# Four 512-column blocks, an unbranched pipeline of tile pairs, and weight splitting on ScalarE and VectorE

## The chip, the cores and the metric

The kernel runs on one core of a Trainium2 chip. The metric is the device time of one execution in microseconds; lower is better. TensorE (PE) multiplies, VectorE (DVE) and ScalarE (ACT) do elementwise work, GpSimd (POOL) does slower elementwise work, and SyncE (SP) issues the DMAs.

## What is computed

The input x is 2 batches x 1024 tokens x 256 features, with one conditioning vector of 256 per batch. Two residual layers follow each other:

```python
# layer 0: weights made per batch from the conditioning vector
c   = layernorm(cond) * gamma + beta
h   = gelu(c @ W1 + bias1)
w   = h @ W2 + bias2                      # 256 -> 256 * 8 * 4
a1, b1, a2, b2 = split(w, 4)              # each (B, 256, 8)
mid = gelu(x @ base_down + (x @ a2) @ b2.T)
x   = x + x + mid @ base_up.T + (mid @ b1) @ a1.T
# layer 1: a shared expert and the two best of four routed experts per batch
gate = softmax(((means of thirds of x) @ gate_w + gate_b) * (1 + scale) + shift)
for e in the two best: out += weight[e] * mask[e] * (gelu(x @ ew1[e] + eb1[e]) @ ew2[e] + eb2[e])
x = x + out + gelu(x @ sw1 + sb1) @ sw2 + sb2      # hidden size 1024
```

`mask[1]` is zero on the middle third of the tokens and `mask[2]` on the first third. All operands are float32. Each product is made from three float32r products: every operand is held as a rounded high part and a low remainder, and low x high, high x high and high x low are summed.

## The kernel before

Everything is transposed: features lie on the 128 partitions (two tiles, KT = 2), tokens in the free dimension. The tokens are cut into six blocks of NB = 342 columns (three thirds of 1024 tokens, two batches; neighbouring thirds share a column).

Layer 0. The low-rank factors a2, b2 and b1, a1 are folded into the base matrices, so that a batch has one effective matrix per stage (down, up). `low_rank` multiplies the hidden conditioning vector, spread into a diagonal (`h_diag`), with the W2 chunks as they land (L734); a rank, a feature tile and a side go to one of four strips of 32 output rows, the four strips in turn. `fold` (L745), and on VectorE `factors` and `effective` (L496 sum, L499 high part, L500 low part), make the effective matrices. `mid_product` and the following loop are the two products of the layer. ScalarE rounds x to `x_hi` (L356), GpSimd subtracts to `x_lo`.

Layer 1. For each expert 2 x 1024 x 256 weights land in `landing`; GpSimd alone splits them (L312 high part, L300 low part) into one of two sets, in two halves of 2048 columns, in `split_expert`. It waits until the products that use the set are done. TensorE runs `expert_up` (16 tiles of a block, through four PSUM banks) and `expert_down` of whole blocks, one behind the other. ScalarE applies Gelu to each tile of `up_ps` (L367), VectorE splits each pair of tiles (`split_pair`: L513 high, L515 low) and adds the down products into x (`add_shared` L627, `add_expert` L640 and L646). A block of a routed expert that the mask hides is skipped with branches in all engines (`unless_hidden`). Each engine runs its program in order and waits on semaphores; the order between engines is written by hand. All products go through `product`, whose three lines are L696, L697 and L698:

```python
def product(dst, w_hi, w_lo, v_hi, v_lo, start, stop):
    mm(dst, w_lo, v_hi, start=start, stop=False)
    mm(dst, w_hi, v_hi, start=False, stop=False) 
    return mm(dst, w_hi, v_lo, start=False, stop=stop)
```

Of the kernel before, what the change touches and what calls it, by code (L numbers as in the profile page):

```python
# [5 lines left out]
P = 128  # L20
B = 2
# [4 lines left out]
E = 4  # L26
TOPK = 2
HIDDEN_FROM = {0: 2, 1: 1}
H = 1024
HT = H // P  # L30
PAIRS = HT // 2
THIRD = T // 3
THIRDS = 3
NB = THIRD + 1
STEP = B * NB
COLS = THIRDS * STEP
BLOCKS = B * THIRDS
W1C = KT * H
W2C = HT * D
BIASC = HT + KT  # L40
EXPERTC = BIASC + W1C + W2C
LN_EPS = 1e-5
BANK = 512


# [4 lines left out]
C_TIMEW = C_BIAS1 + KT  # L50
C_GATEW = C_TIMEW + KT * 2 * E
C_W1 = C_GATEW + THIRDS * KT * E
SMALLC = C_W1 + KT * D

RANK_CUTS = [0, 2, 4, 6, 7, 8]
CHUNKS = len(RANK_CUTS) - 1


UP_BANKS = 4
DOWN_BANKS = 2
ACT_PAIRS = 2
SCALED = 1
MID_TILES = BLOCKS * KT
MID_PAIRS = BLOCKS


def build(nc, xT, small, gate_bias, w2, bias2, base, experts, out):
# [7 lines left out]
    with ctx:  # L77
# [8 lines left out]


        x = sb("x", [P, KT, COLS])
        x_hi = sb("x_hi", [P, KT, COLS], f32r)
        x_lo = sb("x_lo", [P, KT, COLS], f32r)  # L90
        landing = sb("landing", [P, EXPERTC])
        wa_hi = sb("wa_hi", [P, W1C + W2C], f32r)
        wa_lo = sb("wa_lo", [P, W1C + W2C], f32r)
        act_out = sb("act_out", [P, UP_BANKS, NB])
        bias_set = sb("bias_set", [P, 2, BIASC])
        par = sb("par", [P, SMALLC])
        gbias = sb("gbias", [P, 3 * E])
        ones = sb("ones", [P, P])
        diff = sb("diff", [P, KT, B])
        diff2 = sb("diff2", [P, KT, B])  # L100
# [6 lines left out]
        sums = sb("sums", [P, THIRDS, KT, B])  # L107
# [10 lines left out]
        weights = sb("weights", [P, B * TOPK])  # L118
# [4 lines left out]
        mark = ExitStack()  # L123
        sub = ExitStack()
        w2_a = sb("w2_a", [P, RANK, KT, 2 * D], stack=sub)
        sub.close()
        mid_hi = sb("mid_hi", [P, KT, COLS], f32r, stack=mark)
        mid_lo = sb("mid_lo", [P, KT, COLS], f32r, stack=mark)
        w2_b = sb("w2_b", [P, RANK, KT, 2 * D], stack=mark)
        h_diag = sb("h_diag", [P, RANK * (KT * 32 + 1)], stack=mark)  # L130
        lr_half = sb("lr_half", [64, D], stack=mark)
        lr = sb("lr", [64, 2, D], stack=mark)
        lr_left = sb("lr_left", [64, 2, B, D], stack=mark)
        b2s = sb("b2s", [64, 2 * D + B], stack=mark)
        base_w = sb("base_w", [P, 2, KT, D], stack=mark)
        eff = sb("eff", [P, B, KT, D], stack=mark)
        eff_hi = [sb(f"eff_hi{s}", [P, B, KT, D], f32r, stack=mark) for s in range(2)]
        eff_lo = [sb(f"eff_lo{s}", [P, B, KT, D], f32r, stack=mark) for s in range(2)]
        mark.close()

        wb_hi = sb("wb_hi", [P, W1C + W2C], f32r)
        wb_lo = sb("wb_lo", [P, W1C + W2C], f32r)
        h_hi = sb("h_hi", [P, 2, HT, NB], f32r)
        h_lo = sb("h_lo", [P, 2, HT, NB], f32r)
        wbias = sb("wbias", [P, KT])

        sets = [(wa_hi, wa_lo), (wb_hi, wb_lo)]
        SET_A, SET_B = 0, 1

        up_ps = pb("up_ps", [P, UP_BANKS, BANK])  # L150
        down_ps = pb("down_ps", [P, DOWN_BANKS, KT, BANK])

        SUM_PS = up_ps[:, 0, 0:B]
        VAR_PS = up_ps[:, 0, B:2 * B]
        HC_PS = up_ps[:, 1, 0:KT * B]
        MOD_PS = up_ps[:, 2, 0:B * 2 * E]
        GATE_PS = down_ps[:, 0, 0, 0:B * E]
        LR_PS = down_ps[:, 0, 1, 0:D]
        EFF_PS = [down_ps[:, 1, b, :] for b in range(B)]


        s_small = sem("small_loaded")
        s_w2 = [sem(f"w2_loaded{c}") for c in range(2 * CHUNKS)]
        s_aux = sem("factor_bias_loaded")
        s_base = [sem(f"base_loaded{s}") for s in range(2)]
        s_x = [sem(f"x_loaded{t}") for t in range(THIRDS)]
        s_w1land = sem("first_weights_landed")
        s_w2land = sem("second_weights_landed")
# [3 lines left out]
        s_diag0 = sem("diag_cleared")  # L172
        s_pe_small = sem("small_product_done")
        s_dve = sem("dve_step_done")
        s_act_small = sem("act_small_done")
        s_diag = sem("diag_ready")
        s_lr = sem("lowrank_product_done")
        s_lr_ready = sem("lowrank_ready")
        s_effps = sem("effective_product_done")
        s_eff = sem("effective_weights_ready")  # L180
        s_xhi = sem("x_hi_written")
        s_xsplit = sem("x_split")

        s_up = sem("up_product_done")
        s_gelu = sem("gelu_done")
        s_hi = sem("hi_written")
        s_split = sem("pair_split")
        s_down = sem("down_product_done")
        s_evac = sem("down_bank_free")
        s_x1hi = sem("layer0_hi_written")  # L190
        s_x1lo = sem("layer0_lo_written")
# [5 lines left out]
        s_wset = sem("weight_set_ready")  # L197
        s_pool = sem("pool_step_done")
        s_wbias = sem("weighted_bias_ready")
        s_acc = sem("bias_added")  # L200
# [3 lines left out]
        def col(b, t):  # L204

            return t * STEP + b * NB

        def down_done(blocks, tiles=0):

            return blocks * KT + tiles  # L210

        def down_left(blocks, tiles=0):

            return blocks * KT + (KT * DOWN_BANKS + tiles)

        def slot_order():

            return [(s, t, s * THIRDS + t) for s in range(TOPK) for t in range(THIRDS)]

        def chosen(eng, b):  # L220

            return [eng.value_load(top_int[0:1, ds(b, 1), s:s + 1], min_val=0, max_val=E - 1)  # L222
                    for s in range(TOPK)]

        def unless_hidden(eng, expert, t, work, skip):


            if t not in HIDDEN_FROM:
                work()
            else:  # L230
                with eng.If(expert != HIDDEN_FROM[t]):
                    work()
                with eng.Else():
                    skip()


        @block.sync
        def _(sp):
            sp.dma_start(par[:, :], small).then_inc(s_small, 16)
            sp.dma_start(gbias[:, :], gate_bias.partition_broadcast(P)).then_inc(s_small, 16)  # L240

            def load_w2(dst, stage, c):
                r = slice(RANK_CUTS[c], RANK_CUTS[c + 1])
                sp.dma_start(dst[:, r, :, :], w2[stage, :, r, :, :]).then_inc(  # L244
                    s_w2[CHUNKS * stage + c], 16)
            def load_x(t):
                n = slice(t * STEP, (t + 1) * STEP)
                sp.dma_start(x[:, :, n], xT[:, :, n]).then_inc(s_x[t], 16)

            def load_base(stage):  # L250
                sp.dma_start(base_w[:, stage, :, :], base[:, stage, :, :]).then_inc(s_base[stage], 16)

            for c in range(CHUNKS):
                load_w2(w2_a, 0, c)
                if c == 0:
                    sp.dma_start(b2s[:, :], bias2).then_inc(s_aux, 16)
            load_x(0)
            load_base(0)
# [672 lines left out]
```

## Time and profile before

| | |
|---|---|
| median of 3 runs | 352.57 us (349.61 to 353.47) |
| span of the profiled execution | 351.5 us |
| TensorE busy | 314.1 us, 89% |
| VectorE busy | 200.8 us, 57% |
| ScalarE busy | 98.7 us, 28% |
| GpSimd busy | 73.9 us, 21% |
| first expert product starts | 67.34 us |
| DMA moved | 24.26 MB |

The busy time of TensorE is a union of overlapping records: each product's record is longer than the step from its start to the next start. The price of a product is the step. The granted clock is given as a share of 2.4 GHz; its lower level is 1.2 GHz. The profiled span is that of one execution, the median that of three.

### The profile page before, as it was taken

To read this page: it belongs to the slowest core of one execution; us is meant where nothing else is said; L and a number is where in the kernel's file an instruction comes from. 1 tells how busy PE (TensorE), PEld (TensorE's weight loads), DVE (VectorE), ACT (ScalarE), POOL (GpSimd) and SP (SyncE) were. 2 spreads that over 40 slices of the span, in tenths; PEclk is the share of its full clock that TensorE was granted. 3 is DMA by queue.
4 is the path that set the end of the run, shared out by engine and by line. 5 is a ranking of instruction groups with operands and counts; after the bars stand their busy time and mean duration, and the time that the engine had idled before them with its cause. 6 is when DMAs were issued, how large, how long until landed. Compare 5 with 4: busy or idle time off the path is not lost.

```text
span 351.5 us, 5562 instructions
## 1 busy us (share of the span) xinstructions
PE 314.1 (89%) x1952; PEld 302.6 (86%) x1953; DVE 200.8 (57%) x288; ACT 98.7 (28%) x192; POOL 73.9 (21%) x45
## 2 busy tenths in 40 slices
PE   2967866999997999999679999999998599999994
PEld 2537656999997999999679999999998599999994
DVE  1166798787358415722984537399528854454171
ACT  4132442556024304501141404214102323140130
POOL 1043693000192000003910000490019300000000
PEclk9987987999998999999969999999999699999999
DMA  7999300000606000000060000007010000000101
GB/s 194 390 417 408 133 2 1 1 2 0 226 15 239 2 0 0 0 0 1 0 240 1 3 0 2 1 2 279 5 70 7 0 0 0 0 0 0 40 28 52
DMA packets 6095, 24.26 MB, mean 69 GB/s; under 512 B 768, under 2 KB 2304, under 8 KB 4032
## 3 DMA queue, kind: packets, MB, share of 16 engines
q1 hardware_dynamic: 6080, 24.05, 18.4%
q8 instruction: 10, 0.16, 0.2%
q14 instruction: 5, 0.04, 0.0%
HBM read 21.95 MB, written 2.10 MB: 68 GB/s over the span
## 4 chain that ended last, share of the span: by engine, by line
PE 74%; DVE 13%; issue 4%; DMA 4%; SPq 1%; DVEq 1%; ACT 1%; ACTq 0%
PE down_ps L696 13%; PE down_ps L698 13%; PE down_ps L697 13%; PE up_ps L696 11%; PE up_ps L697 11%; PE up_ps L698 11%; DVE h_lo L515 4%; DMA w_a<-w 4%; DVE eff_lo L500 3%; DVE h_hi L513 2%; DVE eff_hi L499 2%; ACT act_out L367 1%; DVEq L222 1%; SPq L244 1%; DVE eff L496 1%
## 5 line engine op out<-in xcount | busy, mean ns | idle before, releaser
L367 ACT ACTIVATE act_out<-up_ps,bias 128x342 f32<-128x342 f32 x136 | 72.7, 546 | 194.1 <-PE up_ps L698 156.6
L515 DVE TENSOR_TENSOR h_lo<-act_out,h_hi 128x684 fp32r<-128x684 f32 x68 | 83.7, 1231 | 2.3
L513 DVE CAST h_hi<-act_out 128x684 fp32r<-128x684 f32 x68 | 41.9, 615 | 39.9 <-ACT act_out L367 39.4
L696 PE MATMUL up_ps<-x_hi,wa_lo 128*128 (+1 forms) x176 | 57.1, 325 | 2.3 <-ACT act_out L367 2.3
L696 PE MATMUL down_ps<-h_hi,wa_lo 128*128 128x342 f32 x176 | 56.5, 321 | 0.9 <-issue 0.6
L697 PE MATMUL up_ps<-x_hi,wa_hi 128*128 (+1 forms) x176 | 56.7, 322 | 0.0
L698 PE MATMUL up_ps<-x_lo,wa_hi 128*128 (+1 forms) x176 | 56.5, 321 | 0.0
L698 PE MATMUL down_ps<-h_lo,wa_hi 128*128 128x342 f32 x176 | 56.2, 319 | 0.0
L697 PE MATMUL down_ps<-h_hi,wa_hi 128*128 128x342 f32 x176 | 56.1, 319 | 0.0
L696 PE MATMUL up_ps<-x_hi,wb_lo 128*128 x96 | 33.5, 348 | 10.6 <-ACT act_out L367 10.6
L320 POOL TENSOR_SCALAR bias<-landing 128x10 f32<-128x10 f32 x5 | 1.5, 299 | 169.8 <-DVE x L646 73.1
L646 DVE SCALAR_TENSOR_TENSOR x<-down_ps,weights,x 128x342 f32 x22 | 12.5, 574 | 43.1 <-PE down_ps L698 42.9
L696 PEld LDWEIGHTS up_ps<-x_hi,wa_lo 128*128 128x128 f32 x176 | 33.7, 192 | 2.6 <-issue 2.6
L696 PEld LDWEIGHTS down_ps<-h_hi,wa_lo 128*128 128x128 f32 x176 | 33.1, 188 | 1.5 <-issue 0.8
L697 PEld LDWEIGHTS up_ps<-x_hi,wa_hi 128*128 128x128 f32 x176 | 33.8, 192 | 0.0
L698 PEld LDWEIGHTS up_ps<-x_lo,wa_hi 128*128 128x128 f32 x176 | 33.7, 191 | 0.0
L697 PEld LDWEIGHTS down_ps<-h_hi,wa_hi 128*128 128x128 f32 x176 | 33.3, 189 | 0.0
L698 PEld LDWEIGHTS down_ps<-h_lo,wa_hi 128*128 128x128 f32 x176 | 33.2, 188 | 0.0
L697 PE MATMUL up_ps<-x_hi,wb_hi 128*128 x96 | 32.8, 341 | 0.0
L698 PE MATMUL up_ps<-x_lo,wb_hi 128*128 x96 | 32.6, 339 | 0.0
L696 PE MATMUL down_ps<-h_hi,wb_lo 128*128 128x342 f32 x96 | 30.7, 320 | 0.0
L698 PE MATMUL down_ps<-h_lo,wb_hi 128*128 128x342 f32 x96 | 30.6, 319 | 0.0
(117 smaller groups left out, 432.3 us busy)
## 6 DMA issues: line engine op xcount, KB each, us to landing
landing<-experts SPq DMA_DIRECT2D x5, 1029.0 KB, 5.0
landing<-experts SPq DMA_DIRECT2D x5, 1024.0 KB, 7.0
w_a<-w SPq DMA_DIRECT2D x3, 1024.0 KB, 10.3
w_b<-w SPq DMA_DIRECT2D x3, 1024.0 KB, 18.6
x<-xT SPq DMA_DIRECT2D x3, 684.0 KB, 16.7
yT<-x SPq DMA_DIRECT2D x12, 171.0 KB, 3.9
w_a<-w SPq DMA_DIRECT2D x2, 512.0 KB, 12.6
w_b<-w SPq DMA_DIRECT2D x2, 512.0 KB, 17.5
```

What stands on the lines that cost most here:

```text
L222: return [eng.value_load(top_int[0:1, ds(b, 1), s:s + 1], min_val=0, max_val=E - 1) for s in range(TOPK)]
L244: sp.dma_start(dst[:, r, :, :], w2[stage, :, r, :, :]).then_inc(s_w2[CHUNKS * stage + c], 16)
L367: nc.scalar.activation(act_out[:, ht % UP_BANKS, :], up_ps[:, ht % UP_BANKS, 0:NB], func, **bias).then_inc(s_gelu, 1)
L496: step(v.tensor_tensor(eff[:, b, :, :], EFF_PS[b].rearrange("p (k n) -> p k n", k=KT), base_w[:, stage, :, :], ALU.add))
L499: step(v.tensor_copy(eff_hi[stage][:, b, :, :], eff[:, b, :, :]))
L500: v.tensor_tensor(eff_lo[stage][:, b, :, :], eff[:, b, :, :], eff_hi[stage][:, b, :, :].bitcast(fp32), ALU.subtract).then_inc(s_eff, 1)
L513: v.tensor_copy(hi, src).then_inc(s_hi, 1)
L515: v.tensor_tensor(lo, src, hi.bitcast(fp32), ALU.subtract).then_inc(s_split, 1)
L646: v.scalar_tensor_tensor(x[:, k, ds(c, NB)], down_ps[:, parity, k, 0:NB], weight, x[:, k, ds(c, NB)], ALU.mult, ALU.add).then_inc(s_evac, 1)
L696: mm(dst, w_lo, v_hi, start=start, stop=False)
L697: mm(dst, w_hi, v_hi, start=False, stop=False)
L698: return mm(dst, w_hi, v_lo, start=False, stop=stop)
```

## The change

1. The tokens are cut into four blocks of 512 columns (two batches, two halves). The third boundaries fall inside blocks, so results are added in two pieces (`PARTS`) with a weight and a bias per third; a hidden third has weight zero, and its product is made all the same. No branch is left.
2. The expert part is one list of 12 block visits (4 of the shared expert, then 2 batches x 2 slots x 2 halves) with four steps each. A step makes two up tiles; the down products of the same two tiles follow two steps later. The down products accumulate over the four steps of a visit.
3. An expert's weights are cut into four pieces of 1024 columns, each with the up and down weights of one tile pair. ScalarE makes the high part and VectorE the low part, at fixed places in their programs. GpSimd only sets constants.
4. VectorE makes `x_lo`. Expert biases are selected by one-hot products from a table.
5. The prologue: statistics with `bn_stats` on VectorE instead of products with ones, tables loaded ahead on ScalarE, W2 in eight chunks, a and b sides apart, strips chosen by rank (`r % 4`), biases added by a product, effective matrices made in halves, another DMA order.

Cut to what matters:

```diff
-            pe.wait_ge(s_small, 32)
-            pe.wait_ge(s_const, 1)
-            for k in range(KT):
-                last = mm(SUM_PS, ones[:, :], cond[:, k, :], start=k == 0, stop=k == KT - 1)
...
-                    for r in range(RANK_CUTS[c], RANK_CUTS[c + 1]):
-                        for k in range(KT):
-                            for side in range(2):
-                                row = 32 * (2 * k + side)
-                                last = mm(LR_PS[row:row + 32, :], h_diag[:, at:at + 32],
-                                          w2_sb[:, r, k, side * D:(side + 1) * D],
-                                          start=r == 0, stop=r == RANK - 1)
+            def rank_rows(dst, rows_sb, r, k, part):
+                quad = 32 * (r % 4)
+                at = r * KT * 32 + k * 32
+                return mm(dst[quad:quad + 32, :], h_diag[:, at:at + 32], rows_sb[:, part, :],
+                          start=False, stop=True, skip_group_check=True)
+            def rank_side_a(stage, c):
+                pe.wait_ge(s_w2[stage][c], 16)
+                for r in range(4 * c, 4 * c + 4):
+                    for k in range(KT):
+                        last = rank_rows(LRA_PS, rows_sb, r, k, (r - 4 * c) * KT + k)
...
+            rank_side_a(0, 0)
+            pe.wait_ge(s_modprod, 1)
...
+            rank_side_a(0, 1)
+            rank_side_b(0, 0)
+            fold(0, 0)
+            rank_side_b(0, 1)
+            fold(0, 1)
+            pe.wait_ge(s_lrb_sb, KT)
+            rank_bias(1)
...
+            for blk in range(BLOCKS - 1):
+                mid_tiles(blk)
+            pe.wait_ge(s_lra_sb, 1)
+            rank_side_a(1, 0)
+            rank_side_a(1, 1)
+            rank_side_b(1, 0)
+            fold(1, 0)
+            rank_side_b(1, 1)
+            fold(1, 1)
+            mid_tiles(BLOCKS - 1)
+            for blk in range(BLOCKS):
+                mid_down(blk)
```

SyncE:

```diff
+            load_w2(0, 0)
+            load_w2(0, 1)
+            load_base(0)
+            load_w2(0, 2)
+            load_x(0)
+            load_w2(0, 3)
+            load_x(1)
+            load_x(2)
             for c in range(CHUNKS):
+                load_w2(1, c)
+            sp.wait_ge(s_eff, KT * B)
             load_base(1)
+            load_x(3)
+            for q in range(PAIRS):
+                sp.dma_start(landing[:, q, :], experts[E, :, q, :]).then_inc(s_land[q], 16)
...
+                for q in range(PAIRS):
+                    sp.wait_ge(s_wlo, (unit - 1) * PAIRS + q + 1)
+                    sp.dma_start(landing[:, q, :], src[:, q, :]).then_inc(s_land[q], 16)
```

GpSimd loses both splits:

```diff
-            def subtract(lo, src, hi, done):
-                nc.gpsimd.tensor_tensor(lo, src, hi.bitcast(fp32), ALU.subtract).then_inc(done, 1)
...
-                split(hi[:, 0:W1C], lo[:, 0:W1C], landing[:, BIASC:BIASC + W1C], s_wset)
```

ScalarE:

```diff
+            def weight_hi(unit, q):
+                act.wait_ge(s_land[q], 16 * (unit + 1))
+                if unit >= 2:
+                    act.wait_ge(s_dn, free_after(unit, q) + 1)
+                a.activation(wset(unit, q)[0], landing[:, q, :], ACT.Identity).then_inc(s_whi, 1)
+            x1_half(0)
+            weight_hi(0, 0)
+            x1_half(1)
+            x1_half(2)
+            weight_hi(0, 1)
+            x1_half(3)
+            for g in range(STEPS):
+                gelu_pair(MID_PAIRS + g, ACT.Gelu_apprx_tanh, expert_bias)
+                if g < 2:
+                    weight_hi(0, 2 + g)
+                if g == 5:
+                    act.wait_ge(s_shift, 1)
+                    a.activation(probs[:, :, :], z[:, :, :], ACT.Exp).then_inc(s_exp, 1)
+                    a.preload_act_table(ACT.Gelu_apprx_tanh)
...
+                        if g == split_at(u, p):
+                            weight_hi(u, p)
```

VectorE:

```diff
+            def weight_lo(unit, q):
+                dve.wait_ge(s_whi, unit * PAIRS + q + 1)
+                hi, lo = wset(unit, q)
+                v.tensor_tensor(lo, landing[:, q, :], hi.bitcast(fp32),
+                                ALU.subtract).then_inc(s_wlo, 1)
...
+            rank_b(1, 0)
+            effective(1, 0, 0)
+            effective(1, 0, 1)
+            x_rest(3, 0)
+            rank_b(1, 1)
+            effective(1, 1, 0)
+            effective(1, 1, 1)
+            mid_split(BLOCKS - 1)
+            layer0_result(0)
+            weight_lo(0, 0)
+            layer0_result(1)
+            x_rest(0, 1)
+            layer0_result(2)
+            weight_lo(0, 1)
+            layer0_result(3)
...
+            for g in range(STEPS):
+                if g >= RING:
+                    dve.wait_ge(s_dn, g - RING + 1)
+                split_pair(MID_PAIRS + g, h_hi[:, g % RING, :, :], h_lo[:, g % RING, :, :])
+                if g < 2:
+                    weight_lo(0, 2 + g)
+                if 2 <= g < 5:
+                    x_rest(g - 1, 1)
+                if g == 4:
+                    dve.wait_ge(s_xhi, 2 * BLOCKS)
+                    aggregate()
+                if g == 5:
+                    route_logits()
...
+                    if g == max(n * PAIRS + PAIRS - 1 + LAG, 9 + n):
+                        result(n)
```

TensorE:

```diff
+            def expert_up(g):
+                n, q = divmod(g, PAIRS)
+                unit, blk = VISITS[n]
+                if g < BLOCKS * PAIRS and q == 0:
+                    pe.wait_ge(s_xlo, BLOCKS + blk + 1)
+                pe.wait_ge(s_wlo, unit * PAIRS + q + 1)
+                for j in range(2):
+                    tile = MID_TILES + 2 * g + j
+                    pe.wait_ge(s_gelu, tile - 3)
...
+            def expert_down(g):
+                pe.wait_ge(s_split, MID_PAIRS + g + 1)
+                for dt in range(KT):
+                    if q == 0:
+                        pe.wait_ge(s_evac, tile - 3)
...
+            for g in range(STEPS + LAG):
+                if g == 5:
+                    pe.wait_ge(s_gprod, 1)
+                    pe.wait_ge(s_evac, MID_TILES)
...
+                if g == PAIRS + LAG:
+                    pe.wait_ge(s_shift, 1)
+                if g < STEPS:
+                    expert_up(g)
+                if g >= LAG:
+                    expert_down(g - LAG)
```

## Rows read from the trace of the kernel before

**Rows 1.** Busy time of each engine, from the page (share of the span, instructions)

```profile
PE 314.1 (89%) x1952; PEld 302.6 (86%) x1953; DVE 200.8 (57%) x288; ACT 98.7 (28%) x192; POOL 73.9 (21%) x45
```

**Rows 2.** Timeline of TensorE and its weight loads: start us, duration us, line, idle before

```profile
149.55 0.32 PE L697 MATMUL down_ps<-h_hi,wa_hi 128*128 128x342 f32 x1
...
155.97 0.32 PE L696 MATMUL down_ps<-h_hi,wa_lo 128*128 128x342 f32 x1
...
108.75 0.65 PE L696 MATMUL up_ps<-x_hi,wa_lo 128*128 x1 [2.33 <-ACT act_out L367]
...
276.74 0.29 PEld L696 LDWEIGHTS up_ps<-x_hi,wb_lo 128*128 128x128 f32 x1 [4.57 <-ACT act_out L367]
...
277.19 0.33 PEld L698 LDWEIGHTS up_ps<-x_lo,wb_hi 128*128 128x128 f32 x1
...
282.04 0.33 PEld L697 LDWEIGHTS up_ps<-x_hi,wb_hi 128*128 128x128 f32 x1
```

**Rows 3.** Costliest groups of the page, and the gate sums' instructions by line (ns min/median/max)

```profile
L696 PE MATMUL up_ps<-x_hi,wa_lo 128*128 (+1 forms) x176 | 57.1, 325 | 2.3 <-ACT act_out L367 2.3
...
L696 PE MATMUL up_ps<-x_hi,wb_lo 128*128 x96 | 33.5, 348 | 10.6 <-ACT act_out L367 10.6
...
L830 PE MATMUL down_ps<-gate_prod,ones x12: 172/256/256, 74.9 to 76.0; 128*128 128x8 f32 x12
```

**Rows 4.** Table of windows: stretch, length, busy us of PE, PEld, DVE, ACT, POOL; clock; DMA

```profile
67.34:346.90 279.56, 265.66 (x1646) 263.59 (x1644) 160.03 (x238) 77.36 (x147) 49.42 (x20) 0.97 0.10 37
...
5.30:18.10 12.80, 9.85 (x75) 6.11 (x75) 2.18 (x12) 2.96 (x5) 0.00 (x0) 1.00 0.99 376
...
268.00:276.70 8.70, 3.44 (x21) 2.89 (x19) 8.63 (x5) 1.54 (x4) 7.22 (x3) 0.95 0.00 0
```

**Rows 5.** Timeline of VectorE and GpSimd while a weight half is split

```profile
103.59 4.36 DVE L515 TENSOR_TENSOR h_lo<-act_out,h_hi 128x684 fp32r<-128x684 f32 x1
...
107.87 0.50 DVE L513 CAST h_hi<-act_out 128x684 fp32r<-128x684 f32 x1
108.41 0.87 DVE L515 TENSOR_TENSOR h_lo<-act_out,h_hi 128x684 fp32r<-128x684 f32 x1
...
103.27 3.95 POOL L300 TENSOR_TENSOR wb_lo<-landing,wb_hi 128x2048 fp32r<-128x2048 f32 x1
```

**Rows 6.** Timeline of VectorE, the effective weights of layer 0

```profile
24.29 0.69 DVE L500 TENSOR_TENSOR eff_lo<-eff,eff_hi 128x512 fp32r<-128x512 f32 x1
...
45.04 0.43 DVE L499 CAST eff_hi<-eff 128x512 fp32r<-128x512 f32 x1
```

**Rows 7.** Timeline of TensorE: rank products, first bulk product, and the rank products' records by line

```profile
11.76 3.64 PE L734 MATMUL down_ps<-w_a,h_diag 128*32 128x256 f32 x32
...
18.15 0.64 PE L734 MATMUL down_ps<-w_a,h_diag 128*32 128x256 f32 x8 [0.66 <-DMA w_a<-w]
...
29.89 0.55 PE L696 MATMUL up_ps<-x_hi,eff_lo 128*128 x1 [1.83 <-DVE eff_lo L500]
...
37.27 2.80 PE L734 MATMUL down_ps<-w_b,h_diag 128*32 128x256 f32 x48
...
L734 PE MATMUL down_ps<-w_a,h_diag x64: 379/634/637, 11.8 to 18.4; 128*32 128x256 f32 x64
```

**Rows 8.** Durations of the other operations: results, x halves, Gelu

```profile
37.73 1.43 ACT L356 ACTIVATE x_hi<-x 128x684 fp32r<-128x684 f32 x2
...
57.74 0.49 ACT L393 ACTIVATE x_hi<-x  x1 [7.27 <-DVE x L532]
59.31 0.87 DVE L532 SCALAR_TENSOR_TENSOR x<-x,down_ps 128x684 f32<-128x684 f32 x1 [1.03 <-PE down_ps L698]
...
154.89 0.57 DVE L627 SCALAR_TENSOR_TENSOR x<-down_ps,bias,x 128x342 f32 x1 [4.71 <-PE down_ps L698]
...
L367 ACT ACTIVATE act_out<-up_ps,bias 128x342 f32<-128x342 f32 x136 | 72.7, 546 | 194.1 <-PE up_ps L698 156.6
```

**Rows 9.** Timeline, the last product

```profile
346.73 0.32 PE L698 MATMUL down_ps<-h_lo,wa_hi 128*128 128x342 f32 x1
```

More of the change, by code:

```diff
@@ L196, in build, with wset, free_after, split_at @@
         s_route = sem("routing_ready")
[L197 to L200, printed above, removed]
+        s_biases = sem("expert_biases_ready")
+        s_whi = sem("weight_hi_ready")
+        s_wlo = sem("weight_lo_ready")
         block = ctx.enter_context(nc.Block())
[L204 to L234, printed above, removed]
+        def wset(unit, q):
+            hi, lo = sets[unit % 2]
+            return hi[:, q, :], lo[:, q, :]
+        def free_after(unit, q):
+            return max(i for i, (u, _) in enumerate(VISITS) if u == unit - 2) * PAIRS + q
+        def split_at(unit, q):
+            return 10 + q if unit == 1 else free_after(unit, q) + LAG + 1
         @block.sync
@@ new lines, in _ @@
+            dve.wait_ge(s_small, 16)
+            for b in range(B):
+                at = C_CROW + b * D
+                last = v.bn_stats(stats[:, b, :], par[:, at:at + D])
+            step(last)
+            for b in range(B):
+                last = v.bn_aggr(moments[:, b, :], stats[:, b, :])
+            last.then_inc(s_var, 1)
+            cond = par[:, C_COND:C_COND + KT * B].rearrange("p (k b) -> p k b", k=KT)
+            dve.wait_ge(s_var, 1)
+            step(v.tensor_tensor(cnorm[:, :, :], cond, over_k(moments[:, :, 0]), ALU.subtract))
@@ L549, in _ @@
-            result(0, [1])
-            result_lo(0)
-            with dve.Fori(1, THIRDS) as i:
-                result(i)
-                result_lo(i)
-            x5 = x[:, :, :].rearrange("p k (t b n) -> p t k b n", b=B, t=THIRDS)
-            step(v.tensor_tensor(sums[:, 0:2, :, :], sums[:, 0:2, :, :], x5[:, 0:2, :, :, NB - 1],
-                                 ALU.subtract))
-            head, wrist, proprio = (sums[:, t, :, :] for t in range(THIRDS))
-            v.tensor_tensor(aggs[:, 2, :, :], wrist, proprio, ALU.add)
@@ new lines, in fold @@
+            def fold(stage, lh):
+                pe.wait_ge(s_lra_sb, stage + 1)
+                pe.wait_ge(s_lrb_sb, KT * stage + lh + 1)
+                for b in range(B):
+                    for k in range(KT):
+                        at = k * D + lh * P
+                        last = mm(EFF_PS[b][:, at:at + P], lr_a[:, b, k * P:(k + 1) * P],
+                                  lr_b[:, lh * P:(lh + 1) * P], start=True, stop=True)
+                    last.then_inc(s_fold, 1)
+            pe.wait_ge(s_aux, 16)
@@ new lines, with expert @@
+    base = np.stack([rows(a["L0_cond_base_down"]).reshape(P, KT, D),
+                     rows(a["L0_cond_base_up"].T).reshape(P, KT, D)])
+    def expert(w1_, w2_):
+        up = w1_.reshape(KT, P, PAIRS, 2 * P).transpose(1, 2, 0, 3).reshape(P, PAIRS, -1)
+        down = w2_.reshape(PAIRS, 2, P, D).transpose(2, 0, 1, 3).reshape(P, PAIRS, -1)
+        return np.concatenate([up, down], axis=2)
+    experts = np.stack([expert(a["L1_cond_ew1"][e], a["L1_cond_ew2"][e]) for e in range(E)]
+                       + [expert(a["L1_cond_sw1"], a["L1_cond_sw2"])])
```

1000 lines of the change are left out of this document (456 added, 544 removed).

## The prediction

> **What bounds the kernel now.** The page first: TensorE is busy 89% of the span, VectorE 57%, ScalarE 28%, GpSimd 21% [rows 1]. So the first question is what one product costs, the second where TensorE waits. A stretch at full clock gives the price: 42 products start between 149.55 and 155.97, 41 steps of 156.6 ns [rows 2]. At 2.4 GHz, 342 columns are 142.5 ns, so 14 ns come on top. From 277.19 to 282.04 the granted clock is at its lower level: 17 steps of 285 ns, and 342 columns at 1.2 GHz are exactly that, the 14 ns are gone [rows 2].
>
> Experts run from 67.34 to 346.9. They are 17 blocks (one of 18 is skipped, as the counts 176 and 96 of a line add up to 272 = 17 x 16 [rows 3]) of 96 products: 1632 x 156.6 = 255.6 us. The stretch is 279.6 long [rows 4]; the gate sums take 1.2 [rows 3]; 22.8 us are neither. The table of windows and the timeline show where: there are three pauses, one of 2.3 us before 108.75 [rows 2], two of 5.3, of which 268 to 276.7 is shown (3.44 busy of 8.70) [rows 4], and after each the clock stays at its lower level for a while (from 276.74 past 282.04, [rows 2]).
>
> The timeline gives the cause: while GpSimd writes a weight half (3.8 to 4.0 us), VectorE's subtraction of 684 elements takes 4.36 us, and 0.87 as soon as GpSimd is done [rows 5]. TensorE waits for ScalarE's Gelu, that for VectorE to free its tile. There are ten such weight halves, two of them in the first layer, where VectorE makes the effective weights of the down products (a quiet subtraction of 512 elements is 0.69 [rows 6]).
>
> **The change, part by part.** *Products.* Nothing is skipped now: 12 visits (4 shared, 8 routed) x 96 = 1152 products of 512 columns, 5.6% more columns than 17 x 342. The trace has no 512-column product. Bounds: no extra at all above 512/2.4, 213; the extra proportional to columns, 156.6 x 512/342 = 234.4. I take a fixed extra, 213.3 + 14 = 227.3 ns, because at the lower clock the extra vanishes, as a fixed step that hides behind the longer stream would. 1152 x 0.2273 = 261.8 us, 6.2 more than now. Each ns of this price is worth 1.25 us (96 first-layer products included).
>
> The Trainium skill, "TensorE: Matmul & The Clock Gate", section "Back-to-back issue gap", gives N/2.4 + 2.5 ns at full clock. By it the 342-column step would be 145; the trace has 156.6 and disagrees. For 512 the page gives 216.
>
> *Start.* Until 18.15 TensorE waits for the last chunk of the first factor weights [rows 7]; the load of 376 GB/s [rows 4] puts the same chunk at 18.7 to 20.5 now (5.6 MB, x tiles before it). LayerNorm statistics leave TensorE; I let the first rank product start at 10.5 (11.76 now, [rows 7]). But the rank products change order. Now a rank's four products go to four strips of 32 output rows, one after another: two records a product, 32 records of 634 ns fit in 3.64 us (0.23 us a product); from 37.27, at full clock, 48 of 379 fit in 2.80 (0.12) [rows 7]. So four run at once, and a round takes (3.64 - 0.634)/7 = 0.43 us, half of that at full clock. After, two successive products share a strip. Bounds for a group of 8 (256 wide) or 16 (128 wide): still packed, 1.8 us at the low clock and 0.95 at full; no overlap, 16 records x 0.43 = 6.8, and 3.4. I take pairs in series with the next strip overlapping, 3.4 and 1.75. Stage 0: 10.5, group 13.9, modulation 14.9, groups 18.3 and 21.7, copy and fold 23.2, group 26.6, copy, half fold and three VectorE steps (1.2) 28.7; first up product 29.0 (29.89 for the bulk now, [rows 7]). 36 products, 8.2, plus 1.7 of low clock: 38.9. Stage 1 at full clock: three groups 44.1, copy and fold 45.1, fourth 46.9, but VectorE is at two effective halves and an x remainder till 48.4, copy and fold 49.4, block 3's 12 products 52.1, first down block 54.8. Call that M. Weights and x land by about 38, ahead of their use. Three further blocks end at M + 8.2 = 63.0; 1 us of low clock makes 64.0, against 67.34. With packed strips it is 57.6, with serial ones 82.
>
> *VectorE and ScalarE.* GpSimd keeps its memsets only, so all durations are the quiet ones. From pairs of rows: subtraction of 1024 elements 1.23, cast 0.70 (0.87 and 0.50 at 684, 0.69 and 0.43 at 512), result 0.72 (0.57 at 342, 0.87 at 684), Gelu 0.68 (0.55 at 342), x half 0.85 a tile in two pieces (0.49 for one of 342), ScalarE weight piece 0.98 (1.43 for two of 684) [rows 5, 6, 8]. A step of the pipeline is 24 products, 5.46 us. VectorE's worst has split 1.93, weight remainder 1.23 and result 2.0 = 5.2: it fits; ScalarE has 2.3. A down pair uses what was ready two steps earlier, so in the steady part nothing waits. Results in two thirds-pieces cost 0.2 each more and are covered; uncovered they would be 12 x 0.4 = 5 us. Output DMAs and the four pieces of each expert are issued by SP over 20 us ahead; they are hidden. VectorE's ring wait (four pairs) holds the splits behind it, but the down it waits for ended a step before.
>
> *The turn between layers* is new and costs. ScalarE and VectorE now own weight pieces, x halves and results in one program order. From M: results 0 end 1.44, x halves 2.42, weight piece 0 high 3.40 and low 4.63, results 1 6.07, x remainder 7.30 (TensorE wants it at 8.2, good). Results 2 8.74, ScalarE halves 9.72, piece 1 high 10.70, low 11.93: TensorE wants it at 10.91, stall 1.0. Results 3 13.37, halves 14.35, Gelu pair 0 15.71, split 17.64, piece 2 low 18.87: TensorE had ended pair 1 at 14.66, stall 4.2. At step 5 the gate sums wait for the aggregate: pair 4 is up at 32.5, Gelu 33.2, split 35.1, remainder 36.35, six small steps of 0.2 make 37.5, TensorE came at 35.25: 2.3. Step 6 waits for the logits: 0.9. Sum 8.4. Two of these are as long as the pauses of now: after 4.57 idle the low clock lasted 5.6 us, which costs half of it, 2.8 [rows 2]; for the shorter one I estimate 1.7. Together 4.5. Bounds: 0 and 20. The 22.8 us of now go away with GpSimd's copies and the branches. After the first six steps nothing is late.
>
> *End.* From the last product to the end 4.6 now [rows 9]; the last result in two pieces and a transfer of 256 KB instead of 171 make it 5.1.
>
> Sum: 64.0 + 261.8 + 1.2 + 8.4 + 4.5 + 5.1 = 345.0, against 67.3 + 255.6 + 1.2 + 22.8 + 4.6 = 351.5. That is -6.5. The median of the runs is 352.57, 1.1 over the profiled span; 352.57 - 6.5 = 346.
>
> **Rivals.** *Cheap wide product:* the 14 ns are not paid by a longer product. For: they vanish at 285 ns, so a weight load or an issue that takes some 157 ns beside every product would do it. Against: the gate sums load 128x128 weights every 0.1 us [rows 3]. Then 1248 x 11.6 ns less: 346 - 14 = 332. The Trainium skill's gap rule ("TensorE: Matmul & The Clock Gate", "Back-to-back issue gap") would end there as well.
> *Proportional product:* the array takes 2.18 columns per ns at full clock. For: 156.6 is not 145. Then +8.9: 355. The wider product buys nothing and the 5.6% more columns are paid. It is slower than before from 232.5 ns on.
> *Serial strips:* rank products of one strip block all that follow. For: the order does put them together. Against: the records overlap freely now. Place: before the first mid product and before block 3. +18: 364. It decides from about 4.5 us a group at the low clock instead of 3.4.
> *Copies hidden anyway or little gained* is inside the range: if the turn costs nothing, 333; if it costs 20, 353.
>
> **Numbers.** Forecast (product 222 to 231 ns, strips and turn about as summed, 340 to 352) 0.47; cheap product 0.22; proportional 0.20; serial strips 0.11. About 1% is what a measurement of this kernel can tell from no change: under 349.0 is faster, over 356.1 slower. Forecast gives 0.80 of its share to faster, 0.17 to same; cheap all to faster; proportional 0.05, 0.55 and 0.40; serial strips almost all slower. Faster 0.61, same 0.20, slower 0.19. Eight in ten: the cheap case's centre less a little, 331, to 358 above the proportional one.
>
> **What would show it.** In the stretch at full clock, start to start of the up products: 227, or 216, or 234. First 512-column product near 29 and experts' first at 64; the records of the rank products, 32 in 3.4 us at the low clock. VectorE's subtraction of 1024 near 1.23 everywhere, GpSimd under 1%. TensorE's waits: a piece's remainder (about 4 us), the gate products (about 2), then none. Wrong would be: waits inside the steady part, VectorE over 5.5 us a step, or a start later than 70.

## The result and the profile after

| | before | after |
|---|---|---|
| median | 351.47 us (4 runs, 349.61 to 353.47) | 338.29 us (4 runs, 336.26 to 339.41) |
| span of the profiled execution | 351.5 us | 337.6 us |
| first expert product | 67.34 us | 60.13 us |
| TensorE busy | 89% | 94% |
| VectorE busy | 57% | 52% |
| GpSimd busy | 21% | 0% |

The ratio is 0.961, with a 95% interval of 0.954 to 0.967: 13.2 us less where the forecast was 6.5 less. Executions of one kernel fall into a faster and a slower group, so ratios, and the medians of the last two sections of experiments, are those of the faster group alone. The changed kernel's page, busy time, granted clock and the costliest groups:

```profile
PE 316.0 (94%) x1504; PEld 256.5 (76%) x1504; DVE 174.4 (52%) x271; ACT 112.0 (33%) x176; POOL 1.4 (0%) x22
...
PEclk9999999979989999999999999999999999999999
...
L318 ACT ACTIVATE act_out<-up_ps,bias_sel 128x512 f32<-128x512 f32 x64 | 44.1, 689 | 118.6 <-PE up_ps L661 118.6
L466 DVE TENSOR_TENSOR h_lo<-act_out,h_hi 128x1024 fp32r<-128x1024 f32 x48 | 58.8, 1225 | 1.6
```

Against [rows 3] and [rows 8], VectorE's subtraction is always quiet: 1225 ns for 1024 elements on average, where the forecast had 1.23. Beyond the turn between the layers ScalarE, and VectorE behind it, wait for TensorE and not the other way round. The lower clock is left in two of the 40 slices, those of 68 to 76 and of 93 to 101 us. The timeline of TensorE shows the four waits that are left in the expert part, by the first product after each:

```profile
63.20 0.51 PE L659 MATMUL up_ps<-x_hi,wa_lo 128*128 128x512 f32 x1 [0.18 <-DVE wa_lo L471]
...
69.81 0.50 PE L659 MATMUL up_ps<-x_hi,wa_lo 128*128 128x512 f32 x1 [3.55 <-DVE wa_lo L471]
...
90.36 1.64 PE L813 MATMUL down_ps<-gate_prod,ones 128*128 128x8 f32 x12 [2.31 <-DVE gate_prod L522]
...
100.03 0.50 PE L659 MATMUL up_ps<-x_hi,wa_lo 128*128 128x512 f32 x1 [0.99 <-DVE z L539]
```

The table of windows (columns as in [rows 4]) shows the steady part without a gap, and the clock at its lower level (granted share 0.54 and 0.52) after the two longer waits:

```profile
130.00:330.00 200.00, 200.00 (x884) 165.72 (x883) 102.48 (x126) 64.53 (x88) 0.00 (x0) 1.00 0.13 40
71.40:74.80 3.40, 3.40 (x10) 2.63 (x9) 1.36 (x2) 1.21 (x2) 0.00 (x0) 0.54 0.00 0
91.80:95.10 3.30, 3.30 (x9) 2.63 (x10) 0.00 (x0) 0.24 (x1) 0.00 (x0) 0.52 0.02 5
```

In the steady part products start 226.7 ns apart (67 steps from 129.63 to 144.82).

The profiled span term by term, in us:

| | before | forecast | after |
|---|---|---|---|
| first expert product | 67.3 | 64.0 | 60.1 |
| products of the experts | 255.6 | 261.8 | 261.2 |
| gate sums | 1.2 | 1.2 | 1.5 |
| waits and low clock | 22.8 | 8.4 + 4.5 | 7.0 + 3.2 |
| last product to the end | 4.6 | 5.1 | 3.5 |
| not placed | | | 1.1 |
| span | 351.5 | 345.0 | 337.6 |

The waits are the four above. The low clock is counted as half of the stretches 71.47 to 74.7 and 91.86 to 95.0.

### The profile page after: what moved, and what is told of

The parts are those of the page before. It is cut to its first block, busy times and chain, and to the rows that moved or that the text cites. A ratio compares the mean times of both kernels' runs of the same rounds, so it can differ in the third digit from the quotient of the medians.

```text
span 337.6 us, 3790 instructions
## 1 busy us (share of the span) xinstructions
PE 316.0 (94%) x1504; PEld 256.5 (76%) x1504; DVE 174.4 (52%) x271; ACT 112.0 (33%) x176; POOL 1.4 (0%) x22
## 4 chain that ended last, share of the span: by engine, by line
PE 82%; DVE 8%; DMA 3%; ACT 3%; issue 1%; SPq 1%; DVEq 0%
PE up_ps L659 14%; PE up_ps L661 14%; PE up_ps L660 14%; PE down_ps L659 12%; PE down_ps L660 12%; PE down_ps L661 12%; DMA w<-w 3%; DVE x_lo L458 2%; PE down_ps L697 2%; ACT x_hi L348 1%; PE down_ps L671 1%; ACT act_out L318 1%; DVE h_lo L466 1%; DVE wa_lo L471 1%; DVE x L480 1%
## 5 line engine op out<-in xcount | busy, mean ns | idle before, releaser
L464 DVE CAST h_hi<-act_out 128x1024 fp32r<-128x1024 f32 x48 | 33.3, 695 | 121.9 <-ACT act_out L318 121.9
L318 ACT ACTIVATE act_out<-up_ps,bias_sel 128x512 f32<-128x512 f32 x64 | 44.1, 689 | 118.6 <-PE up_ps L661 118.6
L466 DVE TENSOR_TENSOR h_lo<-act_out,h_hi 128x1024 fp32r<-128x1024 f32 x48 | 58.8, 1225 | 1.6
L659 PE MATMUL up_ps<-x_hi,wa_lo 128*128 128x512 f32 x128 | 51.5, 402 | 4.7 <-DVE wa_lo L471 3.7
L661 PE MATMUL up_ps<-x_lo,wa_hi 128*128 128x512 f32 x128 | 51.0, 399 | 0.0
L660 PE MATMUL up_ps<-x_hi,wa_hi 128*128 128x512 f32 x128 | 50.9, 398 | 0.0
L659 PE MATMUL down_ps<-h_hi,wa_lo 128*128 128x512 f32 x128 | 50.1, 391 | 0.0
L660 PE MATMUL down_ps<-h_hi,wa_hi 128*128 128x512 f32 x128 | 49.9, 390 | 0.0
L661 PE MATMUL down_ps<-h_lo,wa_hi 128*128 128x512 f32 x128 | 49.9, 389 | 0.0
L318 ACT ACTIVATE act_out<-up_ps,par 128x512 f32<-128x512 f32 x32 | 21.8, 687 | 55.5 <-PE up_ps L661 55.5
L661 PE MATMUL down_ps<-h_lo,wb_hi 128*128 128x512 f32 x64 | 24.9, 390 | 0.0
```

Source lines behind the costliest of these rows:

```text
L318: a.activation(act_out[:, pair % 2, j, :], up_ps[:, 2 * (pair % 2) + j, :], func, **bias(j)).then_inc(s_gelu, 1)
L464: v.tensor_copy(hi, src).then_inc(s_hi, 1)
L466: v.tensor_tensor(lo, src, hi.bitcast(fp32), ALU.subtract).then_inc(s_split, 1)
```

## The experiments

My theory of the change: wide products cost 14 ns of fixed time each, GpSimd's copies caused the pauses of the kernel before, and the turn between the layers costs what the program order of ScalarE and VectorE costs. The rivals: another price of a product, strips that block one another, and pauses made by branches. `widths`, `strip_runs`, `one_strip` and `gpsimd_lo` were executed once each, so only their profiles are read; every other kernel has four executions or more.

### The price of a product by its width

```diff
+WIDTHS = [512] * 4 + [448, 400, 384, 342, 320, 256, 344, 512]
...
-                        last = product(up_ps[:, tile % 4, :], hi[:, at:at + P], lo[:, at:at + P],
-                                       x_hi[:, blk, k, :], x_lo[:, blk, k, :], k == 0, k == KT - 1)
+                        last = product(up_ps[:, tile % 4, 0:c], hi[:, at:at + P], lo[:, at:at + P],
+                                       x_hi[:, blk, k, 0:c], x_lo[:, blk, k, 0:c], k == 0, k == KT - 1)
```

The down products are cut alike. The columns left out are not computed, so only the steps are read.

> The kernel after, but the products of routed visits 5 to 12 stream only 448, 400, 384, 342, 320, 256, 344 and 512 of their 512 columns; the rest of the block is left uncomputed, so the time is not that of the whole work. Fixed-extra theory (my forecast): start to start is columns/2.4 plus about 14 ns at every width: 200.7, 180.7, 174.0, 156.5, 147.3 and 120.7 ns for 448, 400, 384, 342, 320 and 256. Proportional theory: columns/2.18, so 205, 183, 176, 157, 147 and 117 ns, and 235 for 512. Floor theory (some 156 ns beside every product): 342, 320 and 256 all stay near 156 ns, and 448 and more come out at columns/2.4 plus little.

The mean step from start to start, 96 products a width (262 at 512), against columns/2.4:

| columns | 256 | 320 | 342 | 384 | 400 | 448 | 512 |
|---|---|---|---|---|---|---|---|
| step, ns | 120.0 | 146.8 | 157.3 | 172.7 | 180.0 | 203.1 | 227.3 |
| above columns/2.4 | 13.3 | 13.5 | 14.8 | 12.7 | 13.3 | 16.4 | 14.0 |

In the timeline of TensorE, two products of 256 columns:

```profile
237.14 0.28 PE L660 MATMUL up_ps<-x_hi,wb_lo 128*128 128x256 f32 x1
237.26 0.28 PE L661 MATMUL up_ps<-x_hi,wb_hi 128*128 128x256 f32 x1
```

The extra stays between 12.7 and 16.4 ns while the width doubles. Proportional cost would give 10.6 ns at 256 and 21.1 at 512 if it fits 342; a floor of 156 ns would hold 320 and 256 up. Both fall. What takes the 14 ns is not shown, and they are not the same everywhere: in layer 0 of the kernel after, 47 steps from 48.93 to 59.90 are 233.4 ns each, 20 above columns/2.4. By the Trainium skill, "TensorE: Matmul & The Clock Gate", section "Back-to-back issue gap", the extra would be 2.5 ns; every width measured here is 10 ns or more above that.

### Rank products and their strips

Two kernels move the ranks to other strips of output rows. In the first, ranks 2i and 2i+1 share strip i, in the second all share strip 0.

```diff
-                quad = 32 * (r % 4)
+                quad = 32 * (r // 2)
```

> The kernel after with ranks 2i and 2i+1 in strip i, so that four successive products share a strip on the b side and the a side uses two strips in each group. Queue theory (products wait for their strip without holding back the others): the b groups stay at about 2.0 us at the low clock, the a groups double to about 3.6. In-order theory (a product that waits for its strip holds back all behind it; my prediction): b groups 5 us or more, a groups 6 or more at the low clock, and the first mid product 6 us later or more.

> The kernel after with all ranks in strip 0: no overlap is possible. Both theories: a group takes about 6.8 us at the low clock and 3.4 at the full one instead of 2.0 and 0.95. It measures the price of the serial case: first expert product about 15 to 20 us later, span 352 to 358. If strips play no part, nothing changes.

The last group of 16 products (32 records) of stage 1, at the full clock in all three, in the timeline of TensorE. After:

```profile
41.63 1.12 PE L671 MATMUL down_ps<-w,h_diag 128*32 128x128 f32 x32
```

`strip_runs`:

```profile
43.04 2.46 PE L671 MATMUL down_ps<-w,h_diag 128*32 128x128 f32 x32
```

`one_strip`:

```profile
51.08 3.68 PE L671 MATMUL down_ps<-w,h_diag 128*32 128x128 f32 x32
```

Two successive products in a strip cost next to nothing: 1.12 us for 16 products 128 wide is about the rate of [rows 7], 2.80 for 24 that are 256 wide. Four in succession double the time, and one strip for all makes it 3.3 times. So neither of my two pictures fits. 2.46 us is what the in-order picture expected of `strip_runs` (5 us at half the clock), but the 1.12 of the kernel after is not what it expected there. My reading is that a waiting product doesn't hold back the next at once, but four in a row do; how many may wait is not shown.

The spans are 339.0 and 349.3, the first expert product is at 61.54 and 70.19. The serial rival thus cost 10 to 12 us in this execution, not the 18 that I had summed nor the 15 to 20 expected of this run; it isn't what the change does. Neither figure is the price of the strips alone: in both runs the bias products before the first up product took about 1.12 us, against 2.07 in the kernel after, so the clock had risen earlier in them.

### What starts when, with an unchanged start

The first expert product comes at 60.13 in the kernel after, and at 56.0 and 57.0 in the kernels `gate` and `gpsimd_lo`, which leave everything up to there as it is. The fourth group of rank products differs between these executions, in the same timeline, after:

```profile
19.60 1.96 PE L671 MATMUL down_ps<-w,h_diag 128*32 128x128 f32 x32
```

and `gate`:

```profile
19.49 1.12 PE L671 MATMUL down_ps<-w,h_diag 128*32 128x128 f32 x32 [0.95 <-DMA w<-w]
```

The same group takes 1.96 us in one execution and 1.12 in the other. I read that as the two levels of TensorE's clock. The granted clock of the windows doesn't show it (it reads 1.00 from 15 to 20 us in both), but the steps do: in the kernel after, 512-column products start 0.43 us apart from 27.32 to 29.45 and 0.23 from 30.23 on, which are the lengths of 512 columns at 1.2 GHz and of the full-clock step. When the level rises in the start differs by execution, and with it the first expert product by 3 to 4 us. Kernels are therefore compared below from the first expert product on where a single profile is read, and by medians otherwise.

### GpSimd makes weight remainders again

```diff
+            for u in range(1, UNITS):
+                for q in range(PAIRS):
+                    pool.wait_ge(s_whi, u * PAIRS + q + 1)
+                    hi, lo = wset(u, q)
+                    nc.gpsimd.tensor_tensor(lo, landing[:, q, :], hi.bitcast(fp32),
+                                            ALU.subtract).then_inc(s_wlo, 1)
...
-                        if g == split_at(u, q):
-                            weight_lo(u, q)
```

> The kernel after, but GpSimd makes the low parts of the routed experts' weights, at the time ScalarE's high part is ready. Port theory (GpSimd's copy slows VectorE four to five times, and that made the pauses of the kernel before): VectorE's subtraction of 1024 elements goes from 1.23 to 4 us or more while GpSimd runs (2 us a piece), but the two steps of slack hide it: span within 2 us of 337.6. Rival (VectorE slows and TensorE waits at once): pauses at steps 10 to 13, 15 to 18 and so on, span over 342. Second rival (the slowing came from the 2048-element copies or their place only): VectorE stays at 1.23.

The span is 334.5, 3.1 less than after and so outside the 2 us that were expected, but all of that is the start: from the first expert product on it is 277.5, as after (337.6 - 60.1 = 277.5). And VectorE didn't slow at all, as the second rival had it; its 48 subtractions have the mean of 1226 ns. VectorE and then GpSimd in the timeline:

```profile
150.48 1.23 DVE L472 TENSOR_TENSOR h_lo<-act_out,h_hi 128x1024 fp32r<-128x1024 f32 x1
```

```profile
150.68 3.29 POOL L287 TENSOR_TENSOR wa_lo<-landing,wa_hi 128x1024 fp32r<-128x1024 f32 x1 [7.59 <-ACT wa_hi L347]
```

The two overlap, and the one that started first kept its 1.23. It was GpSimd's that became long: 3.29 us for 1024 columns, where 2048 took 3.95 [rows 5]. That made me read [rows 5] again: the slow subtraction starts 0.32 us after GpSimd's instruction, at 103.59, and ends at 107.95; GpSimd's ends at 107.22, and 0.73 is about the subtraction's own 0.87. So it isn't slowed: it waits for the whole GpSimd instruction. (The profile's spans of GpSimd are rough, so the 0.73 is no exact figure.)

Not every instruction of VectorE waits. In the kernel before, a result that reads only one of its two tensors from SBUF and the other, `down_ps`, from PSUM, ran inside a GpSimd subtraction and kept its 0.57 us of [rows 8]:

```profile
98.04 0.57 DVE L627 SCALAR_TENSOR_TENSOR x<-down_ps,bias,x 128x342 f32<-128x342 f32 x1 [6.04 <-PE down_ps L698]
```

```profile
97.50 3.82 POOL L300 TENSOR_TENSOR wb_lo<-landing,wb_hi 128x2048 fp32r<-128x2048 f32 x1
```

The next section asks whether the waiting made the pauses.

### GpSimd's copies: fewer, in small pieces, later

`few_copies` is the kernel before with 8 columns instead of 2048 in each half of the last three experts. The weights used there are stale.

```diff
+                c = W1C if n < 2 else 8
+                split(hi[:, 0:c], lo[:, 0:c], landing[:, BIASC:BIASC + c], s_wset)
```

> The kernel before, but GpSimd splits only 8 columns of each half for the last three experts; their weights are stale, the rest is the same, so that the time is that of the kernel without three of the five copies. Copy theory: two of the three pauses (5.3 us idle each and about 2.8 us of low clock after each) go, 351.5 becomes about 335 to 338. Rival (the pauses come from branches and register loads at the turn of the loop): under 4 us are gained, 347 or more.

Ratio 0.958 (0.950 to 0.966), median 336.15 against 351.37: 15.2 us less. The branches are all still there. TensorE's waits for ScalarE's Gelu came down from 13.0 us to 3.0: the two pauses of 5.3 us are gone, and each was worth 7.6 us with its low clock. The pause of 2.3 us before 108.75 is still there (2.28 before 107.99), as its copies are.

`small_copies` keeps all the copying, but cuts each GpSimd instruction into eight:

```diff
+                for c in range(0, W1C, 256):
+                    last = nc.gpsimd.tensor_scalar(hi[:, c:c + 256], src[:, c:c + 256], 1.0, 0.0,
+                                                   ALU.mult, ALU.add)
+                last.then_inc(s_pool, 1)
...
+                for c in range(0, W1C, 256):
+                    last = nc.gpsimd.tensor_tensor(lo[:, c:c + 256], src[:, c:c + 256],
+                                                   hi[:, c:c + 256].bitcast(fp32), ALU.subtract)
+                last.then_inc(done, 1)
```

> The kernel before, with each GpSimd instruction of 2048 columns cut into eight of 256, the same work otherwise. Turn-taking theory (a VectorE instruction that starts after a GpSimd one waits for that whole instruction to end, as 103.59 + 4.36 against 103.27 + 3.95 suggests): VectorE waits for a piece of about 0.5 us at most, its subtraction is 1.4 us or less, the three pauses shrink to under 1 us each, and 351.4 becomes 333 to 340. Rate theory (both are slowed as long as both run): the sum of the slowing stays, VectorE's subtractions inside a copy stay near 4 us, time within 3 us of before.

Ratio 0.923 (0.918 to 0.927): 324.59 against 351.98, 27.4 us less, more than I expected and more than the whole change brings. GpSimd itself is slower for it. One of its groups and VectorE's split of the hidden pairs, by line with shapes apart, then one line of the layer-0 timeline of VectorE:

```profile
L318 POOL TENSOR_TENSOR wa_lo<-landing,wa_hi 128x256 fp32r<-128x256 f32 x48 | 40.3, 874 | 0.5
...
L521 DVE TENSOR_TENSOR h_lo<-act_out,h_hi 128x684 fp32r<-128x684 f32 x68 | 65.9, 968 | 2.3
```

```profile
46.34 1.01 DVE L506 TENSOR_TENSOR eff_lo<-eff,eff_hi 128x512 fp32r<-128x512 f32 x1
```

The mean subtraction of 684 elements is 968 ns, 1231 before, although GpSimd is busy 124 us instead of 74. The waits behind a piece are short: no subtraction of the hidden pairs takes over 1.20 us, where the longest was 4.37. The pauses are gone. The windows in which GpSimd makes the copies that had the two pauses of 5.3 us beside them, here without a gap:

```profile
151.00:175.00 24.00, 24.00 (x155) 24.00 (x154) 17.00 (x21) 9.50 (x18) 22.84 (x33) 1.00 0.00 1
241.00:265.00 24.00, 24.00 (x155) 24.00 (x154) 16.94 (x21) 9.30 (x18) 22.87 (x33) 1.00 0.04 13
```

From the first expert product (58.28) to the end (321.8) it is 263.5 us instead of 284.2, so GpSimd's long instructions made 20.7 of the 22.8 us that the kernel before had beyond its products. The start is 9.1 shorter. Turn-taking is shown, the rate theory falls. The Trainium skill has it so, "SBUF — State Buffer", section "SBUF: two separate sides": VectorE and GpSimd share a port pair as an exclusive lock, taken by a VectorE instruction in a two-port mode or with two SBUF inputs while GpSimd reads SBUF; whoever starts first holds it for the whole instruction, and the other blocks. The trace agrees, with 3.63 us left of GpSimd's instruction in the 4.36 of VectorE's, and with the 0.57 of the result that has one SBUF input.

`late_copy` holds only the first expert's copy back:

```diff
+            pool.wait_ge(s_eff, 2 * B)
             split_expert(0, SET_A)
```

> The kernel before, with GpSimd's split of the shared expert held back until all effective matrices of layer 0 are ready. Turn-taking theory: the last two effective subtractions take 0.69 instead of 4.18, the first layer-0 down product starts about 6 to 7 us earlier (near 50), and since the copies (12 us) then end near 61 the expert part starts at 61 to 62 or waits a little for its second half: 3 to 6 us less. Rival (the copies are needed early and the start does not depend on VectorE): the expert part waits for the copies, same time or slower.

Ratio 1.003 (1.000 to 1.006): nothing gained, my expectation missed. The effective subtractions did come down to 0.69, but the instructions behind them now met the copies. VectorE, then GpSimd:

```profile
45.62 0.69 DVE L501 TENSOR_TENSOR eff_lo<-eff,eff_hi 128x512 fp32r<-128x512 f32 x1
...
49.89 3.70 DVE L516 TENSOR_TENSOR mid_lo<-act_out,mid_hi 128x684 fp32r<-128x684 f32 x1
```

```profile
48.56 4.30 POOL L300 TENSOR_TENSOR wa_lo<-landing,wa_hi 128x2048 fp32r<-128x2048 f32 x1
```

The wait went elsewhere in the same chain, and the experts began at 67.72 (67.34 before). This other place gained nothing, while shorter pieces did.

### The turn and the gate

`turn` lets ScalarE make the four high parts before its last layer-0 Gelu, and VectorE the low parts in gaps:

```diff
+            for q in range(PAIRS):
+                weight_hi(0, q)
             gelu_pair(3, ACT.Gelu, no_bias)
...
             rank_b(1, 1)
+            weight_lo(0, 0)
             effective(1, 1, 0)
             effective(1, 1, 1)
+            weight_lo(0, 1)
             mid_split(BLOCKS - 1)
             layer0_result(0)
-            weight_lo(0, 0)
+            weight_lo(0, 2)
             layer0_result(1)
             x_rest(0, 1)
             layer0_result(2)
-            weight_lo(0, 1)
+            weight_lo(0, 3)
             layer0_result(3)
```

> The kernel after with the shared expert's pieces split earlier: ScalarE's four high parts before its last layer-0 Gelu, VectorE's low parts in its gaps. Order theory (the 3.6 us wait at the second expert step comes from the program order of ScalarE and VectorE): the waits for the weight remainder vanish, with them the low clock that follows, so 3.8 + 1.6 = about 5 us less: 332.5 to 333.5. Rival (VectorE has too much work in the turn whatever its order): the wait moves to another operand and less than 2 us are gained.

`gate` moves the aggregates from VectorE's step 4 to 2, and sums, logits and exponential from step 5 to 4 (x remainders go a step or two ahead for it):

```diff
-                if g == 4:
+                if g == 2:
                     dve.wait_ge(s_xhi, 2 * BLOCKS)
                     aggregate()
-                if g == 5:
+                if g == 4:
                     route_logits()
...
-                if g == 5:
+                if g == 4:
                     pe.wait_ge(s_gprod, 1)
```

> The kernel after with the aggregates made at VectorE's step 2, the gate sums at TensorE's step 4 and the logits at step 4. Order theory: the waits of 2.3 and 1.0 us and the low clock after them (1.6) go: 4 to 5 us less, 333. Rival: the sums need ScalarE's last halves, which are late with the turn as it is, so the wait only moves and under 2 us are gained.

> Both of the moves above. Order theory: no wait of TensorE over 0.5 us from the first expert product on, the two gains add: 328 to 330. Rival: they overlap, 332 or more.

| | first expert product to end | gain | median | ratio to before |
|---|---|---|---|---|
| after | 277.5 | | 338.29 | 0.961 (0.954 to 0.967) |
| turn | 327.1 - 55.5 = 271.6 | 5.9 | 331.85 | 0.948 (0.938 to 0.958) |
| gate | 328.9 - 56.0 = 272.9 | 4.6 | 331.38 | 0.950 (0.939 to 0.960) |
| both | 329.0 - 62.9 = 266.1 | 11.4 | 324.28 | 0.924 (0.914 to 0.935) |

The expectations were 5, 4 to 5, and their sum. The waits came from the program order; with both moves the list of waits has none of TensorE in the expert part.

### A version that beats both kernels

`turn_gate2` is the kernel with both moves once more. `tuned` adds two moves in the start, cut to what differs from `turn_gate2`:

```diff
             fold(0, 1)
-            pe.wait_ge(s_lrb_sb, KT)
-            rank_bias(1)
...
             pe.wait_ge(s_lra_sb, 1)
+            pe.wait_ge(s_lrb_sb, KT)
+            rank_bias(1)
             rank_side_a(1, 0)
...
-            x_rest(3, 0)
             rank_b(1, 1)
+            x_rest(3, 0)
```

> The same kernel as turn_gate, for a fair comparison on the chip of this call with the next one. From its first expert product to the end 266 us, as there; the start between 55.5 and 63, so 322 to 330.

> turn_gate with two moves in the start: the two bias products of stage 1 behind the first three blocks' up products instead of before them (2.0 us at the low clock, all on the path to the first up product), and VectorE's x remainder of block 3 behind the copy of the last rank product (TensorE waits 2.4 us for it). Order theory: 2 to 3 us less than turn_gate2. Rival: the first up product then waits for the effective matrix and nothing is gained there, under 1 us in all.

`turn_gate2` has a median of 324.67, ratio 0.922 (0.918 to 0.927), `tuned` 322.79, ratio 0.918 (0.914 to 0.923). The 1.9 us between the medians are a little under the 2 to 3 expected, and the intervals overlap. So the gain of the two moves is not shown: from the first expert product on both take 266 us (326.5 - 60.5 and 321.6 - 55.5), and `turn`, without the two moves, has also started its experts at 55.5. `tuned` is the fastest kernel here, with `small_copies` (0.923) close behind: the kernel before with nothing but shorter GpSimd instructions.

## Why the prediction missed the size

**The direction and most steps held.** The four waits of the turn and the gate were forecast as 1.0, 4.2, 2.3 and 0.9 us, and measured 0.2, 3.6, 2.3 and 1.0. The product was forecast at 227.3 ns, measured 226.7. The rivals of the cheap and the proportional product fall by the table of widths, that of the serial strips by the 1.12 us. VectorE fitted its step: no wait in the steady part.

**The step that failed is the price of the rank products**, "pairs in series with the next strip overlapping, 3.4 and 1.75". They took 1.96 and about 1.12, and three groups in a row at the full clock 2.88, near the packed bound. In the start's sum that is 5.8 us too much for the four groups of stage 0 and 2.3 for the first three of stage 1, 8.1 together. I took the middle of the two bounds for want of a row; but [rows 7] showed at least four records at once in an order where each product has two records, which already spoke against a waiting record that holds others back at once.

**The start was off by only 3.9 of these 8.1 us, and that was luck.** What the sum had priced too low, or at nothing, made up for about half. From the last group of stage 0 to the first up product the sum had 2.4 us and the trace has 5.2 (21.56 to 26.72). The two bias products of stage 1, a part of the change, stand there and took 2.0 of them; the sum has no term for them. A wait for W2 and the first copy and fold took 1.7 more than forecast. The first down block ended at 51.7 where the sum had 54.8, and the first expert product came at 60.1, at 56 to 57 in two others of the same start, where the clock rose earlier. The sum for packed strips, 57.6, was nearer, but it lacks the bias products as well.

**Three smaller terms were too high together.** The low clock after the waits: 4.5 forecast, 3.2 measured, since each stretch lasted 3.1 to 3.2 us where the longer one was forecast at 5.6, as after 4.57 us idle in [rows 2]. The waits themselves 8.4 against 7.0. The end 5.1 against 3.5: I let the larger transfer cost more, and the page of the kernel after has 2.1 us to landing (the median of its transfers) for 256 KB where before 171 KB had 3.9; why, no run shows. All terms together, the span came out 7.4 us under its forecast.

**One reading was right in effect and wrong in kind.** I wrote that VectorE is slowed while GpSimd writes. It waits for its turn. For this change both say the same, since GpSimd is off; for the kernel before, only waiting leaves room for the 27 us of `small_copies`. The branches, which I had put beside the copies as a cause of the pauses, gave nothing that shows: in `small_copies` they are all in place and the pauses are gone.

**What the change was worth.** Taking GpSimd's long instructions away gives about 27 us by `small_copies`. The change gives half of that back: 5.6 us go to wider products over 5.7% more columns, and 10 to the waits of the turn and the gate with their low clock. The rest is the difference of the starts, which runs here don't part further: LayerNorm on VectorE, the DMA order and the halved effective matrices weren't tried singly.

## What to carry to other kernels

When VectorE's instructions are long only now and then, lay GpSimd's beside them: if the long one reads two SBUF operands and ends just after GpSimd's does, it probably waited for its turn, and cutting GpSimd's instruction into pieces can be worth more than moving the work. Price a wider product by its fixed part and its columns, not by the ratio of widths. When work moves between engines that run in program order, walk through the first steps of the new pipeline one instruction at a time; those waits can be forecast, and can be moved before they are measured.

## What the runs showed that I had not expected

- Two fp32 products in succession into one strip of 32 rows overlap with other strips as well as alternating ones (1.12 us for 16), four in succession take 2.46, all in one strip 3.68.
- A GpSimd subtraction of 256 columns takes 0.87 us on average beside a busy VectorE, one of 2048 columns 4.0: eight pieces cost 7.0, and still the kernel is 27 us faster.
- A VectorE instruction that reads one tensor from PSUM kept its 0.57 us in the middle of a GpSimd subtraction of 3.82 us; one with two SBUF tensors took 4.36 instead of 0.87.
- With the same start, the first expert product came between 56.0 and 60.1 us, by when the clock rose in the first 30 us, as read off the steps.
